# Layer 0 of a cross network in high and low parts, with the work beside it put at other places

## What was changed

- In groups 1 to 15 layer 0 is contracted in float32r: ScalarE copies the pair products to a high part `zhi`, VectorE subtracts it from the products to give `zlo`, and each fp32 matmul becomes three float32r ones. The weights are split the same way once, in group 0. Group 0 keeps its fp32 matmuls.
- `z` has one buffer in place of two; its next load waits for the low parts of the group before.
- The pieces (products, high parts, low parts, matmuls) stand at other steps, spread over a group.
- Gathers run further ahead, one at a time, and the addition that joined GpSimd's and VectorE's partial sums moves from VectorE to GpSimd, save in the last tile.
- At the start the weights are issued right behind the ids, without waiting for them; ScalarE loads three parts of the layer-1 weights, and the fourth waits for the operands of group 0's first half. There are 14 warming matmuls in place of 8 in the third batch.
- `s_sb` has five places of 32 samples in place of two of 128, `w0_sb` lies in one of them, and the batch is put in another order for `dense_ctx` and the output.

```diff
 PAIRS = [(0, 1), (1, 3), (3, 5), (5, 7)]
-Z_AFTER = (6, 7, 8, 9)
-R_AT, R_OUT_AFTER = 12, 7
-L0_AT = (20, 22, 23, 25, 26, 28, 29)
-CHI_AFTER, CLO_AFTER, SUM_AFTER = 18, 12, 14
+Z_AFTER, ZLO_AFTER = (0, 1, 4, 6), (2, 5, 8, 9)
+ZHI_AFTER = (2, 4, 8, 12)
+R_AT, R_OUT_AFTER = 8, 5
+L0_AT = (13, 20, 22, 27, 28, 30, 31)
+CHI_AFTER, CLO_AFTER, SUM_AFTER = 19, 13, 14
...
-Z_AFTER_0 = (9, 10, 11, 12)
+Z_AFTER_0, ZLO_AFTER_0 = (8, 9, 10, 11), (10, 11, 12, 13)
+ZHI_AFTER_0 = (15, 16, 17, 18)
 R_AT_0, R_OUT_AFTER_0 = 23, 14
-L0_AT_0 = (27, 29, 30, 32, 33, 35, 36)
-CHI_AFTER_0, CLO_AFTER_0, SUM_AFTER_0 = 21, 14, 15
+L0_AT_0 = (28, 30, 31, 33, 34, 36, 37)
+CHI_AFTER_0, CLO_AFTER_0, SUM_AFTER_0 = 22, 15, 15
 W1_PARTS = [(0, 10), (10, 20), (20, 30), (30, 39)]
-WARM = (14, 8, 8)
+WARM = (14, 8, 14)
...
@@ -78,12 +80,10 @@
 
 def gathers(t):
 
-    g, n = divmod(t, GT)
-    if g == 0:
-        some = ((2, range(0, 4)), (2, range(4, 8)), (2, range(8, SLOTS)), (3, range(0, 3)))[n]
-    else:
-        some = ((g + 2, range(3, 6)), (g + 2, range(6, 9)), (g + 2, range(9, SLOTS)), (g + 3, range(0, 3)))[n]
-    return some
+    def before(t):
+        g, n = divmod(t, GT)
+        return min(g, 2) * 15 + max(g - 2, 0) * SLOTS + n * (4 if g < 2 else 3)
+    return [(2 + i // SLOTS, i % SLOTS) for i in range(before(t), before(t + 1)) if 2 + i // SLOTS < NG]
...
+def place(g):
+
+    turn, n = divmod(g, TG)
+    return turn * TG + (n if turn % 2 == 0 else (n - 1) % TG)
+
+
+def batch_order():
+    order = [0] * B
+    for g in range(NG):
+        order[place(g) * GB:(place(g) + 1) * GB] = range(g * GB, (g + 1) * GB)
+    return order
...
-        s_sb = sb("s_sb", [P, 2, F1, P])
+        s_sb = sb("s_sb", [P, TG + 1, F1, GB])
...
-        w0_sb = sb("w0_sb", [KP, NJ * H])
+        w0_sb = s_sb[0:KP, TG, :, :].rearrange("p f b -> p (f b)")[:, 0:NJ * H]
...
-        z = sb("z", [KP, 2, NJ, GC])
+        z = sb("z", [KP, NJ, GC])
+        zhi = sb("zhi", [KP, NJ, GC], F32R)
+        zlo = sb("zlo", [KP, NJ, GC], F32R)
+        w0hi = sb("w0hi", [KP, NJ * H], F32R)
+        w0lo = sb("w0lo", [KP, NJ * H], F32R)
...
-        def col(t):
-
-            return (t % (TG * GT)) * TB
+        def slot(g):
+
+            turn, n = divmod(g, TG)
+            return n if n or turn % 2 == 0 else TG
+
+        def of_turn(turn, f):
+
+            return s_sb[:, turn % 2:turn % 2 + TG, f, :]
...
-            sp.wait_ge(idx_in, 16)
+            sp.sem_inc(idx_sent, 1)
             sp.dma_start(w0a_st, w0a).then_inc(w0_in, 16)
...
                 if h:
-                    for i in (2, 3):
-                        w1_load(sp, i)
+                    for c, (j0, j1) in enumerate(PAIRS):
+                        sp.wait_ge(half_b_in[0][c], (j1 - j0) * 16)
+                    w1_load(sp, 3)
...
-                if g >= 2:
-                    sp.wait_ge(l0_mm, piece(g - 2, len(pieces(g - 2)) - 1))
+                if g == 1:
+                    sp.wait_ge(l0_mm, piece(0, 1))
+                else:
+                    sp.wait_ge(zlo_done, (g - 1) * len(PAIRS))
                     sp.wait_ge(aux_mm, AUX["R" if g > 2 else "R half", g - 2] + 1)
...
-                if g == 2:
-                    pool.wait_ge(half_out[0], COPIES * 16)
-                    pool.wait_ge(half_out[1], COPIES * 16)
-                elif g > 2:
-                    pool.wait_ge(x_out, (g - 2) * COPIES * 16)
                 for s in some:
+                    if s == 0 and g == 2:
+                        pool.wait_ge(half_out[0], COPIES * 16)
+                        pool.wait_ge(half_out[1], COPIES * 16)
+                    elif s == 0 and g > 2:
+                        pool.wait_ge(x_out, (g - 2) * COPIES * 16)
...
             def last_sums(t):
                 v = prod[:, t % 2, :, :]
-                pool.wait_ge(joined, t + 1)
+                pool.wait_ge(pool_step, t * 4 + 2)
+                pool.wait_ge(dve_step, t * 2 + 2)
+                nc.gpsimd.tensor_tensor(v[:, 0:4, :], v[:, 0:4, :], v[:, 12:16, :], ALU.add).then_inc(pool_step, 1)
+                pool.wait_ge(pool_step, t * 4 + 3)
                 nc.gpsimd.tensor_tensor(v[:, 0:2, :], v[:, 0:2, :], v[:, 2:4, :], ALU.add).then_inc(pool_step, 1)
-                pool.wait_ge(pool_step, t * 3 + 3)
+                pool.wait_ge(pool_step, t * 4 + 4)
                 if t >= 2:
                     pool.wait_ge(aux_mm, AUX["S", t - 2] + 1)
                 nc.gpsimd.tensor_tensor(cur1[:, t % 2, :], v[:, 0, :], v[:, 1, :], ALU.add).then_inc(cur1_done, 1)
...
-                if gathers(t)[0] < NG:
-                    gather(*gathers(t))
+                for g, s in gathers(t):
+                    gather(g, [s])
...
+            def zhi_out(g, c):
+                lo, hi = PAIRS[c]
+                act.wait_ge(z_done, (g + 1) * len(PAIRS) + c + 1)
+                if g >= 2:
+                    act.wait_ge(l0_mm, piece(g - 1, 0))
+                nc.scalar.activation(zhi[:, lo:hi, :], z[:, lo:hi, :], ACT.Copy).then_inc(zhi_done, 1)
...
-                nc.scalar.activation(s_sb[:, t // (TG * GT) % 2, :, col(t):col(t) + TB],
+                g, n = divmod(t, GT)
+                nc.scalar.activation(s_sb[:, slot(g), :, n * TB:(n + 1) * TB],
                                      aux[:, 0:F1 * TB].rearrange("p (b f) -> p f b", b=TB), ACT.Copy).then_inc(aux_out, 1)
...
-            act.wait_ge(idx_in, 16)
-            for i in (0, 1):
+            act.wait_ge(idx_sent, 1)
+            for i in (0, 1, 2):
                 w1_load(act, i)
-            for i in (0, 1):
+            for i in (0, 1, 2):
                 w1hi_out(i)
...
+                    if g == 0 and at == 11:
+                        nc.scalar.activation(w0hi[:, :], w0_sb[:, :], ACT.Copy).then_inc(w0hi_done, 1)
...
+                        for c in range(len(PAIRS)):
+                            if at == (ZHI_AFTER if g else ZHI_AFTER_0)[c]:
+                                zhi_out(g + 1, c)
...
+            def zlo_out(g, c):
+                lo, hi = PAIRS[c]
+                dve.wait_ge(zhi_done, (g - 1) * len(PAIRS) + c + 1)
+                if g >= 2:
+                    dve.wait_ge(l0_mm, piece(g - 1, 0))
+                nc.vector.tensor_tensor(zlo[:, lo:hi, :], z[:, lo:hi, :], zhi[:, lo:hi, :].bitcast(F32),
+                                        ALU.subtract).then_inc(zlo_done, 1)
...
-                dve.wait_ge(dve_step, t * 2 + 2)
-                dve.wait_ge(pool_step, t * 3 + 2)
-                nc.vector.tensor_tensor(v[:, 0:4, :], v[:, 0:4, :], v[:, 12:16, :], ALU.add).then_inc(joined, 1)
+                if t == NT - 1:
+                    dve.wait_ge(dve_step, t * 2 + 2)
+                    dve.wait_ge(pool_step, t * 4 + 2)
+                    nc.vector.tensor_tensor(v[:, 0:4, :], v[:, 0:4, :], v[:, 12:16, :], ALU.add).then_inc(joined, 1)
...
+                        if at == 7:
+                            dve.wait_ge(w0hi_done, 1)
+                            nc.vector.tensor_tensor(w0lo[:, :], w0_sb[:, :], w0hi[:, :].bitcast(F32),
+                                                    ALU.subtract).then_inc(w0lo_done, 1)
...
+                        for c in range(len(PAIRS)):
+                            if at == (ZLO_AFTER if g else ZLO_AFTER_0)[c]:
+                                zlo_out(g + 1, c)
...
-                pe.wait_ge(z_done, (g + 1) * len(PAIRS) + c + 1)
-                ins = nc.tensor.matmul(cur0_ps[:, :], w0_sb[:, j * H:(j + 1) * H], z[:, g % 2, j, :],
-                                       start=(j == 0), stop=(j == NJ - 1))
+                w = slice(j * H, (j + 1) * H)
+                pe.wait_ge(w0lo_done, 1)
+                pe.wait_ge(zlo_done, (g - 1) * len(PAIRS) + c + 1)
+                nc.tensor.matmul(cur0_ps[:, :], w0hi[:, w], zhi[:, j, :], start=(j == 0), stop=False)
+                nc.tensor.matmul(cur0_ps[:, :], w0lo[:, w], zhi[:, j, :], start=False, stop=False)
+                ins = nc.tensor.matmul(cur0_ps[:, :], w0hi[:, w], zlo[:, j, :], start=False, stop=(j == NJ - 1))
```

More of the change, by code:

```diff
@@ L175, in build @@
         idx_in = sem("idx_in")
+        idx_sent = sem("idx_sent")
         rest_in = sem("rest_in")
@@ L195, in build @@
         z_done = sem("z_done")
+        w0hi_done = sem("w0hi_done")
+        w0lo_done = sem("w0lo_done")
+        zhi_done = sem("zhi_done")
+        zlo_done = sem("zlo_done")
         l0_mm = sem("l0_mm")
@@ L279, in _ @@
                         if h or j % 2 == 0:
-                            sp.dma_start(z[:, 0, j, lo:hi],
+                            sp.dma_start(z[:, j, lo:hi],
                                          x_dram[0, COPIES * j:COPIES * j + KP, lo:hi]).then_inc(half_b_in[h][c], 16)
@@ L296, in _ @@
                     for j in range(lo, hi):
-                        sp.dma_start(z[:, u, j, :], x_dram[g, COPIES * j:COPIES * j + KP, :]).then_inc(b_in[u][c], 16)
+                        sp.dma_start(z[:, j, :], x_dram[g, COPIES * j:COPIES * j + KP, :]).then_inc(b_in[u][c], 16)
```

(34 more changed lines are left out.)

## The computation

```python
e = jnp.stack([tbl_0[ids[:, 0]], tbl_1[ids[:, 1]], ...], axis=1)   # (512, 39, 16)
x0 = e; xk = e; outs = []
for W in (f0, f1, f2):                # (39*39, 128), (128*39, 128), (128*39, 128)
    z = jnp.einsum('bfd,bgd->bfgd', x0, xk).reshape(b, f * g, d)
    cur = jnp.einsum('bpd,pm->bmd', z, W)
    outs.append(cur)
    xk = cur
z = jnp.sum(jnp.concatenate(outs, axis=1), axis=-1)                # (512, 384)
h = jnp.concatenate([z, dense_ctx], axis=1)                        # (512, 400)
h = jnp.maximum(h @ W_top1 + b_top1, 0.0)
h = jnp.maximum(h @ W_top2 + b_top2, 0.0)
y = h @ W_top3
```

## The kernel as it stood

| | |
|---|---|
| median of 3 runs | 677.1 us |
| time of the profiled execution | 676.36 us |
| span in its profile | 674.5 us |
| TensorE busy | 652.9 us (97%) |
| VectorE busy | 510.2 us (76%) |
| ScalarE busy | 460.6 us (68%) |
| GpSimd busy | 459.7 us (68%) |

### Profiler output for the unedited kernel

The page is one execution under the profiler, slowest core; times in us unless marked ns, Lnnn a source line. Parts: engine busy times, 40 slices in busy tenths (PEclk is TensorE's granted clock), DMA queues, the critical chain, the costliest instruction groups (busy, mean ns, idle before and its releaser), DMA issues.

```text
span 674.5 us, 10368 instructions
## 1 busy us (share of the span) xinstructions
PE 652.9 (97%) x2900; PEld 499.9 (74%) x2900; DVE 510.2 (76%) x1330; ACT 460.6 (68%) x1604; POOL 459.7 (68%) x437
## 2 busy tenths in 40 slices
PE   3798999999999999999999999999999999999998
PEld 2486767777798777768689686777779777776877
DVE  4288788979846688888892688898984678888880
ACT  2176768777755786969593596868774578786971
POOL 6768797878764587878874469787865458644540
PEclk9699999999999999999999999999999999999999
DMA  5616734032230231415050040504132032130000
GB/s 155 182 44 173 264 79 139 8 104 45 66 81 3 75 72 24 122 23 123 7 139 8 8 133 9 134 13 113 35 83 64 3 98 50 42 103 1 1 1 1
DMA packets 45967, 47.64 MB, mean 71 GB/s; under 512 B 17686, under 2 KB 30213, under 8 KB 45782
## 3 DMA queue, kind: packets, MB, share of 16 engines
q1 hardware_dynamic: 39423, 43.81, 23.7%
q0 software_dynamic: 5664, 1.38, 2.7%
q10 hardware_dynamic: 823, 1.80, 0.9%
HBM read 40.40 MB, written 5.24 MB: 68 GB/s over the span
## 4 chain that ended last, share of the span: by engine, by line
PE 93%; DMA 3%; SPq 1%; ACT 1%; POOL 1%; issue 1%; ACTq 0%; DVE 0%
PE ring L624 21%; PE ring L625 21%; PE ring L626 21%; PE cur_ps L663 14%; PE aux L682 5%; PE aux L676 5%; PE aux L694 2%; DMA z<-x_by_field 1%; PE aux L642 1%; PE aux L699 1%; POOL eg L325 1%; SPq L256 1%; DMA x_by_field<-eg 1%; PE cur_ps L651 1%; DMA eg<-tables,idx 1%
## 5 line engine op out<-in xcount | busy, mean ns | idle before, releaser
L371 ACT ACTIVATE prod<-ring,xr 128x128 f32<-128x128 f32 x1472 | 413.6, 375 | 129.1 <-PE ring L626 119.8
L521 DVE SCALAR_TENSOR_TENSOR prod<-ring,xr,prod 128x128 f32<-128x128 f32 x1024 | 286.0, 343 | 109.8 <-PE ring L626 88.4
L624 PE MATMUL ring<-w1hi,chi 128*128 128x512 f32 (+1 forms) x640 | 305.2, 477 | 0.9 <-DVE clo L507 0.9
L625 PE MATMUL ring<-w1lo,chi 128*128 128x512 f32 (+1 forms) x640 | 250.3, 391 | 0.0
L626 PE MATMUL ring<-w1hi,clo 128*128 128x512 f32 (+1 forms) x640 | 250.1, 391 | 0.0
L325 POOL DMA_INDIRECT eg<-tables,idx x177 | 189.7, 1072 | 48.9 <-issue 48.3
L624 PEld LDWEIGHTS ring<-w1hi,chi 128*128 128x128 f32 x640 | 120.9, 189 | 50.1 <-issue 22.1
L625 PEld LDWEIGHTS ring<-w1lo,chi 128*128 128x128 f32 x640 | 121.4, 190 | 47.7 <-issue 21.6
L626 PEld LDWEIGHTS ring<-w1hi,clo 128*128 128x128 f32 x640 | 120.8, 189 | 26.0
L334 POOL TENSOR_TENSOR prod<-prod 128x512 f32<-128x512 f32 x64 | 94.7, 1479 | 55.0 <-DVE prod L521 55.0
L337 POOL TENSOR_TENSOR prod<-prod 128x512 f32<-128x512 f32 x64 | 88.2, 1378 | 44.3 <-DVE prod L521 40.7
(11 more groups left out here) (65 smaller groups left out, 235.9 us busy)
## 6 DMA issues: line engine op xcount, KB each, us to landing
z<-x_by_field SPq DMA_DIRECT2D x105, 240.0 KB, 5.6
a<-x_by_field SPq DMA_DIRECT2D x15, 240.0 KB
x_by_field<-eg SPq DMA_DIRECT2D x30, 110.0 KB
eg<-tables,idx POOLq DMA_INDIRECT x177, 2.6
w_sb<-w SPq DMA_DIRECT2D x1, 2496.0 KB, 9.7
xbd<-xr SPq DMA_DIRECT2D x128, 10.0 KB
x_by_field<-eg SPq DMA_DIRECT2D x15, 100.0 KB
z<-x_by_field SPq DMA_DIRECT2D x11, 120.0 KB, 3.0
```

The source lines that it names most:

```text
L371: ins = nc.scalar.activation(prod[:, t % 2, FQ * k + i, :], bank(t, q)[:, i * H:(i + 1) * H], ACT.Copy, scale=xr[:, g % 2, n, f:f + 1])
L521: ins = nc.vector.scalar_tensor_tensor(out=v, in0=bank(t, q)[:, i * H:(i + 1) * H], scalar=xr[:, g % 2, n, f:f + 1], in1=v, op0=ALU.mult, ...
L624: nc.tensor.matmul(o, chi[:, g % 2, c], w1hi[:, w], start=True, stop=False)
L625: nc.tensor.matmul(o, chi[:, g % 2, c], w1lo[:, w], start=False, stop=False)
```

## On the chip

The kernel now needs 11.1% more time.

The changed kernel takes 752.0 us (median of 4 runs, 750.75 to 753.78) against 677.07 us for the kernel before: ratio 1.1115, 95% interval 1.1092 to 1.1139. It is 75 us slower where 16 us less were forecast. The profiled execution took 752.9 us, with a span of 751.1 us and a mean granted TensorE clock of 0.955 (0.990 before).

A forecast was written before the change was run, and what follows sets the result against it. The prediction took TensorE to bound the kernel from about 32 to 640 us, with every other engine staying under it. 677.1 - 14.7 (layer 0) - 3 (start) + 2 (stalls) = 661.4 us; predicted 661 us, range 654 to 669 us.

The forecast's parts named there:

- a gain of 14.7 us on TensorE: Layer 0, 15 groups: seven fp32 matmuls of 0.86 us each become three float32r of 0.72 us together; 14.7 us saved.
- The failed step: Load on GpSimd: 63 added additions of about 1.4 us bring it to 83%, still under TensorE.
- The new pass on VectorE: Low-part subtraction: 76.6 us more on VectorE, nearly all 44.3 us of joins lost; about 543 us of 660, under TensorE.
- The start: Kernel start: earlier layer-0 operands, reordered layer-1 weight loads and more warming matmuls should give about 3 us.
- the sum of 661.4: Whole kernel: 677.1 us less 14.7 and 3 us of gains, plus 2 us of stalls.
- The stalls in the first groups: First group: low parts are ready only a step or two before the matmuls that want them; 2 us charged.
- The named way to a slower time: VectorE and GpSimd collide, late subtractions stall TensorE about 2 us a group; about 690 us; chance of slower 0.04.

## Afterwards

### Why the prediction was wrong

The forecast was 661 us by a gain of 14.7 us on TensorE; the kernel took 752.0 us. It was wrong on what bounds the kernel after the change.

- **Main cause: GpSimd became the limit, by the join that moved to it and by VectorE's new passes over SBUF, beside which GpSimd's operations do not run.** With the join put back on VectorE the kernel took 712.7 us, 39.3 us less than 752.0. The join alone, added to the kernel before, made it 711.0 us from 677.0. With the gathers of groups 4 to 15 left out, everything else kept, it took 708.3 us; with the same gathers only put behind the sums, 747.7 us. So it is the amount of work, not its order.
- **The failed step** is "GpSimd gets 63 additions of about 1.4 us, 83%. All stay under TensorE." The size of the addition was nearly right (1.30 us). The 83% meant 548 us of work in 660; it became 603.1 us, which is 80% only because the span grew to 751. The step added busy times of the kernel before and took what was left for free. Two things were missing. First, the time between two operations that the profile counts as idle ("issue", 0.28 us at a gather, 48.3 us in the kernel before, 48.8 after) and in which GpSimd does nothing else. Second, GpSimd and VectorE cannot be filled side by side: when VectorE works on two SBUF tensors, one of the two engines stands, and what it stands is counted as busy. GpSimd's gathers and its old additions, whose number did not change, took 62 us longer in sum. 603 us of work and 49 of gaps are 652 of the 661 us that were forecast, before any wait of GpSimd for VectorE.
- **The new pass on VectorE was priced as VectorE's time only.** "VectorE subtracts as many elements as it multiplies, 76.6 us more" was right in size (78.5 us). Its cost was elsewhere: with the join and the early copy undone, replacing the subtraction by a memset of 912 ns per 1,024 columns (the low parts of the products left out) took the kernel from 697.3 to 671.9 us; subtracting 8 of 512 columns only, which takes away most of VectorE's remaining time for it, gave 670.1 us. So about 25 us for its reads and, within the spread of the runs, 2 us for its time.
- **A third cause was not seen at all.** ScalarE's copy of the next group's row-major values was moved from its slot 7 to slot 5 of a group, which is behind the last layer-1 step of a tile, and a new high-part copy of about 1.1 us stands ahead of both. TensorE's contraction at the end of that tile waits for the copy, 14 times. Putting it back alone gave 741.2 us from 752.0, and 697.3 from 712.7 with the join undone: 10.8 and 15.4 us. The profile's 31 to 34 us of waits on this copy overstate it, since TensorE would have waited for GpSimd next; with the copy put back, the waits for the sum rose from 3.5 to 20.4 us.
- **How far the parts go.** Undone one after the other, the join gave 39.3 us, the copy 15.4 and the reads of the low pass 25.4, 80.1 us from 752.0 to 671.9. The sizes depend on the order: taken first, the copy gave 10.8 and the reads 22.0 us, and taken after the copy the join gave 43.8.
- **The clock added to each wait.** Behind a wait of 3.42 us the matmuls followed each other at 0.43 us for about 3 us, against 0.23 at full clock. The same 3,011 matmuls kept TensorE busy for 669.8 us in the changed kernel (mean granted clock 0.955), and for 638.6 us in the fastest kernel tried, with join and copy undone and 8 of 512 columns subtracted (0.995). Before the change it was busy for 652.9 us. So the 76.6 us by which the span grew are 60 us more of idle time on TensorE and, as an estimate, 31 us of lower clock, less 14 us of gain.
- **The gain was there.** Three float32r matmuls stand 0.23 us apart, 0.70 us against 0.86, where 0.72 was forecast, and TensorE's busy time fell by 14.3 us in that fastest kernel. The start gave the 3 us claimed only where the clock held. In nine profiled executions with the new start the first layer-1 matmul began at 28.0 to 31.6 us, against 31.9 before: at 28.6 with join and copy undone, and at 31.6 in the changed kernel, whose first-half matmuls ran at the lower clock (5.5 us for 12, against 2.9). With all three costs taken away, and most of the low parts with them, the kernel took 670.1 us, 7.0 under the kernel before and 9 over the sum of 661.4.
- **The stalls in the first groups were mis-sized.** They were charged at 2 us. From 50 to 100 us TensorE was busy for 40.6 us in that fastest kernel, against 47.9 in the kernel before. Its waits of 1.6, 1.4, 0.8, 2.3 and 2.6 us there (low parts twice, VectorE's part of the next group, the ring, the sum) make 8.6 us, at a clock of 0.93. From 100 to 600 us it was idle for 0.4 us. So about all of the missing 9 us lies there. Whether other places for the first group's pieces would win them back was not tried; nor were the single buffer of the products and the new order of the gathers undone by themselves.
- **The named way to a slower time was half right.** It said that VectorE and GpSimd would get in each other's way, which they did, and that TensorE would stall because each group's subtraction comes late, 690 us in all, with a chance of 0.04. TensorE waited only 2.6 us for subtractions from 60 to 720 us; the 56 us stood before the contraction that needs GpSimd's sum and ScalarE's copy. That GpSimd had a new job of its own was left out. With join and copy undone the kernel took 697.3 us, near the 690, but there too by 20.4 us of waits for the sum and 4.9 for the subtraction.

### What to carry to other kernels

Before work moves to GpSimd, add up its chain for one tile with the gaps between its gathers and with every VectorE operation that reads two SBUF tensors, and compare that with the tile's time on the bounding engine; the busy share of the span is not the free room. Price a new two-input SBUF pass on VectorE at the engine that stands beside it too. When TensorE waits for two releasers at one instruction, undoing the one that the profile names shows only how much later it comes than the other.

### What the hardware showed that was not expected

VectorE's operations with two SBUF inputs and GpSimd's operations took turns, and the one that stood shows as a longer instruction, not as idle time. In the changed kernel (start us, length us):

```profile
100.75 1.12 DVE L574 SCALAR_TENSOR_TENSOR prod<-ring,xr,prod 128x128 f32<-128x128 f32 x4
101.50 0.46 POOL L379 TENSOR_TENSOR cur<-prod 128x128 f32<-128x128 f32 x1
101.79 1.26 DVE L545 TENSOR_TENSOR z<-z,a 120x1024 f32<-120x1024 f32 x1
101.92 2.28 POOL L364 TENSOR_TENSOR prod<-prod 128x512 f32<-128x512 f32 x1
...
107.41 1.21 DVE L554 TENSOR_TENSOR zlo<-z,zhi 120x1024 fp32r<-120x1024 f32 x1
107.62 1.85 POOL L355 DMA_INDIRECT eg<-tables,idx  x1 [0.31 <-issue]
```

The first of GpSimd's additions (L379) lies beside a VectorE operation whose first input comes from PSUM, and takes its usual 0.46 us. The next starts 0.13 us after a product of two SBUF tensors and takes 2.28 us, against a median of 1.30 us; it ends 1.15 us behind the product. The gather beside the subtraction takes 1.85 us, against a shortest time of 0.98 us. Gathers had this too, though all they are seen to read is their indices.

Over the whole trace it is as clear. GpSimd's 256-element sum (L375) began 38 times while VectorE was in an operation with two SBUF inputs and then took 1.06 to 1.62 us; the other 25 times it took 0.73 or 0.74. Its first addition (L364) took 1.40 to 2.28 us in 30 such cases and 1.26 to 1.30 us in the 34 others. No gather outside such cases took over 1.15 us; in them up to 2.06. The kernel before shows the same, only less often: 10 of its 63 256-element sums began that way and took about 1.74 us, one of the other 53 took 1.87 and the rest at most 0.76. The join on GpSimd was never longer than 1.32 us; where the two meet there, VectorE is the one that stands, as in the product that took 2.29 us beside it.

The Trainium skill, page SBUF — State Buffer, section Who interferes with whom, says that a VectorE instruction with two SBUF inputs contends with a GpSimd instruction that reads SBUF, and that one with at most one SBUF input, outside the two-port modes, does not. The runs agree: with the two-input subtraction turned into a memset, GpSimd's 256-element sum went from 1,156 to 783 ns on average.
